# A times V behind the scores in every round, and an output regroup issued by three queues, in an eight-core attention block

### What is the reference?

```python
def modulated_linear(x, s, aff_w, aff_b, w, b):
    style = s @ aff_w.T + aff_b
    w_mod = w[None, :, :] * style[:, None, :]
    demod = jax.lax.rsqrt(jnp.sum(w_mod * w_mod, axis=2) + EPS)
    w_mod = w_mod * demod[:, :, None]
    return jnp.einsum('bni,boi->bno', x, w_mod) + b
# x (32, 512, 512), s (32, 256); H = 16 heads, D = 32
kx = modulated_linear(x, s, k_aff_w, k_aff_b, k_w, k_b).reshape(B, N, H, D)
q = k = v = kx
A = softmax(einsum('bnhd,bnjd->bnhj', q, k) / sqrt(D))
out = einsum('bnhj,bnjd->bnhd', A, v).reshape(B, N, F)
return x + modulated_linear(out, s, o_aff_w, o_aff_b, o_w, o_b)
```

### What was edited?

`AV_FIRST` goes from two rounds to all that have a round before them: `attention(r - 1)` stands behind the scores and value transposes and ahead of both projections. The low halves of outputs move from the middle of the next round (ahead of its first `turn`) to the end of their own round. The 16 DMAs of each output regroup are dealt to SyncE (8), ScalarE (4, new) and GpSimd (4), where SyncE had 10 in two parts and GpSimd 6; on SyncE they are no longer parted by a `diagonal`, and both parts of `regroup_k(3)` now stand ahead of `diagonal(5)`. On ScalarE `attention_out` moves ahead of the copies of projections, and the bias additions go to other rounds, at their ends.

```diff
-BIASES = {3: 0, 4: 1, 6: 2}
-AV_FIRST = (4, 6)
+BIASES = {1: [(0, 0), (0, 1), (0, 2), (0, 3)], 4: [(1, 0), (1, 1)], 5: [(1, 2), (1, 3)],
+          6: [(2, 0), (2, 1)], 7: [(2, 2), (2, 3)]}
+AV_FIRST = (1, 2, 3, 4, 5, 6, 7)
...
-        OF_POOL = REGROUP[4::2]
-        OF_SP = [hg for hg in REGROUP if hg not in OF_POOL]
+        OF_SP, OF_ACT, OF_POOL = REGROUP[0::2], REGROUP[1::4], REGROUP[3::4]
...
             regroup_k(2, 1)
-            regroup_out(0, slice(0, 4))
+            regroup_out(0)
             diagonal(4)
-            regroup_out(0, slice(4, 10))
-            diagonal(5)
             for part in range(2):
                 regroup_k(3, part)
-            regroup_out(1, slice(0, 5))
+            diagonal(5)
+            regroup_out(1)
             diagonal(6)
-            regroup_out(1, slice(5, 10))
             diagonal(7)
             for c in range(C):
                 store(0, c)
-            regroup_out(2, slice(0, 10))
+            regroup_out(2)
...
+            def regroup_out(b):
+
+                act.wait_ge(s["ot_ready"], Q * b + Q)
+                if b == 0:
+                    act.wait_ge(kt_landed[2], len(K_SP) * DMA)
+                    act.wait_ge(kt_pool[2], len(K_POOL) * DMA)
+                else:
+                    act.wait_ge(s["split_lo"], C * (B - 1 + b))
+                for hh, g in OF_ACT:
+                    oc_dma(act, b, hh, g).then_inc(oc_of_act[b], DMA)
...
+                if r in AV_FIRST:
+                    attention_out(r - 1, 0)
+                    attention_out(r - 1, 1)
+                if r in (2, 4, 6):
+                    regroup_out(r // 2 - 1)
                 if FILLS[r][0] < FIRST_O:
                     project_out(FILLS[r][0])
-                if r > 0:
+                if r > 0 and r not in AV_FIRST:
                     attention_out(r - 1, 0)
                     attention_out(r - 1, 1)
-                if r in BIASES:
-                    for c in range(C if r == 3 else 2):
-                        add_bias(BIASES[r], c)
                 if FILLS[r][1] < FIRST_O:
                     project_out(FILLS[r][1])
-                if r in BIASES and r != 3:
-                    for c in range(2, C):
-                        add_bias(BIASES[r], c)
                 if r in SPLITS:
                     for i in range(C):
                         split_out(SPLITS[r][1], i)
+                for b, c in BIASES.get(r, []):
+                    add_bias(b, c)
...
                 mask_inverses(r)
-                if r - 1 in SPLITS:
-                    for i in range(C):
-                        split_low(*SPLITS[r - 1], i)
                 turn(2 * r)
...
                 turn(2 * r + 1)
                 if FILLS[r][0] >= FIRST_O:
                     finish(FILLS[r][0])
-            for i in range(C):
-                split_low(*SPLITS[ROUNDS - 1], i)
+                if r in SPLITS:
+                    for i in range(C):
+                        split_low(*SPLITS[r], i)
...
                 normalize(2 * r + 1)
+                if r in (2, 4, 6):
+                    regroup_out(r // 2 - 1)
                 for q in HEADS.get(r, []):
                     heads_together(q)
                 if r in (1, 3):
                     regroup_k(r // 2 + 2)
-                if r in (2, 4, 6):
-                    regroup_out(r // 2 - 1)
```

More of the change, by code:

```diff
@@ L169, in build @@
         oc_pool = sems("oc_pool", B + 1)
+        oc_of_act = sems("oc_of_act", B - 1)
         def bank_pair(name):
@@ L269, in diagonal @@
                     kd_dma(sp, r, g).then_inc(s["kd_landed"], DMA)
-            def regroup_out(b, part):
+            def regroup_out(b):
                 sp.wait_ge(s["ot_ready"], Q * b + Q)
@@ L278, in regroup_out @@
                     sp.wait_ge(s["split_lo"], C * (B - 1 + b))
-                for hh, g in OF_SP[part]:
+                for hh, g in OF_SP:
                     oc_dma(sp, b, hh, g).then_inc(oc_landed[b], DMA)
@@ L563, in split_out @@
                     act.wait_ge(oc_pool[b], len(OF_POOL) * DMA)
+                    act.wait_ge(oc_of_act[b], len(OF_ACT) * DMA)
                 split_high("o", b, i)
@@ L669, in attention_out @@
                     act.wait_ge(oc_pool[b - 2], len(OF_POOL) * DMA)
+                    act.wait_ge(oc_of_act[b - 2], len(OF_ACT) * DMA)
                 if b < B - 1:
```

### Where does the old version spend its time?

One profiled execution on the slowest core, in us unless ns is written; L12 is line 12 of the kernel. 1 busy time (PEld: TensorE's weight loads), 2 busy tenths in 40 slices (PEclk: granted clock), 3 DMA queues, 4 the chain that ended last, 5 costly groups with the idle time before them and its releaser, 6 DMA issues.

```text
span 177.5 us, 6940 instructions; the slowest of 8 cores (171.5 to 177.5 us)
## 1 busy us (share of the span) xinstructions
PE 159.3 (90%) x3106; PEld 130.4 (73%) x3106; DVE 102.5 (58%) x156; ACT 86.9 (49%) x141; POOL 91.4 (52%) x100
## 2 busy tenths in 40 slices
PE   7999899999999995999994379999559999899993
PEld 5878699776887974879773147878427877787992
DVE  2200059984765965645451995356997157839832
ACT  3113849219958184473876940075970039422300
POOL 8242007500067499687987697057376034399100
PEclk9999999969999999999999756999965999999999
DMA  5799900268539233742938505151655510154714
GB/s 124 182 322 292 331 29 4 47 220 114 218 76 225 62 90 75 195 113 63 236 83 213 139 9 162 36 132 40 172 187 142 157 63 0 35 147 138 280 63 176
DMA packets 13502, 23.90 MB, mean 135 GB/s; under 512 B 3088, under 2 KB 4336, under 8 KB 13472
## 3 DMA queue, kind: packets, MB, share of 16 engines
q1 hardware_dynamic: 11472, 20.12, 40.3%
q0 software_dynamic: 1760, 3.18, 6.9%
q10 hardware_dynamic: 240, 0.16, 0.3%
HBM read 7.72 MB, written 4.19 MB: 67 GB/s over the span
## 4 chain that ended last, share of the span: by engine, by line
PE 26%; issue 12%; DVE 11%; SPq 11%; POOL 8%; DMA 7%; ACT 7%; ACTq 0%; POOLq 0%; DVEq 0%
PE ps_p L430 17%; DVE split L764 9%; SPq L204 5%; SPq L208 4%; POOL prob L948 3%; PE ps_a L430 3%; ACT split L544 3%; DMA kd<-kt 2%; PE ps_s L445 2%; POOL kt_in L200 2%; ACT kt L583 2%; DMA kt_in<-ks 2%; DMA kt_in<-oc 2%; SPq L211 2%; POOL oc L208 2%
## 5 line engine op out<-in xcount | busy, mean ns | idle before, releaser
L430 PE MATMUL ps_p<-split,wo 128*128 128x512 f32 (+1 forms) x168 | 43.5, 414 | 9.3 <-DVE split L764 5.1
L430 PEld LDWEIGHTS ps_p<-split,wo 128*128 128x128 f32 x168 | 31.7, 214 | 18.8 <-DVE split L764 6.8
L948 POOL TENSOR_TENSOR prob<-ex,inv_quad 128x1024 f32<-128x1024 f32 x16 | 32.3, 2042 | 25.3 <-DVE inv_quad L841 25.3
L430 PE MATMUL ps_p<-split,wk 128*128 128x512 f32 x144 | 37.6, 414 | 0.0
L430 PEld LDWEIGHTS ps_p<-split,wk 128*128 128x128 f32 x144 | 27.4, 196 | 7.1 <-issue 0.8
L851 DVE STREAM_TRANSPOSE pt<-prob 128x1024 f32<-128x1024 f32 x16 | 19.7, 1237 | 15.9 <-POOL prob L948 15.9
L764 DVE SCALAR_TENSOR_TENSOR split<-oc,style,split 128x512 fp32r<-128x512 f32 (+1 forms) x20 | 22.2, 1169 | 1.1 <-ACT split L544 1.1
L652 ACT ACTIVATE ex<-ex 128x512 f32<-128x512 f32 x8 | 5.0, 630 | 35.1 <-DVE ex L826 35.1
L445 PEld LDWEIGHTS ps_s<-kd,kz 128*32 128x32 f32 x1024 | 14.7, 110 | 5.3 <-DMA kd<-kt 3.5
L674 ACT ACTIVATE ot<-ps_a 128x512 f32<-128x512 f32 x16 | 16.2, 1124 | 4.3 <-PE ps_a L477 4.3
L445 PE MATMUL ps_s<-kd,kz 128*32 128x64 f32 x1024 | 16.0, 220 | 2.2 <-DMA kd<-kt 2.2
(11 more groups left out here) (86 smaller groups left out, 209.4 us busy)
## 6 DMA issues: line engine op xcount, KB each, us to landing
kd<-kt SPq DMA_DIRECT2D x32, 128.0 KB, 2.9
out<-xs SPq DMA_DIRECT2D x16, 256.0 KB, 2.8
xs<-in_x SPq DMA_DIRECT2D x3, 1024.0 KB, 7.7
oc<-ot SPq DMA_DIRECT2D x30, 64.0 KB, 2.6
oc<-ot POOLq DMA_DIRECT2D x18, 64.0 KB, 2.4
ks<-in_k_w_t SPq DMA_DIRECT2D x4, 256.0 KB, 7.5
xs<-in_x SPq DMA_DIRECT2D x4, 256.0 KB, 7.7
oc<-in_o_w_t SPq DMA_DIRECT2D x1, 1024.0 KB, 14.5
```

The source lines that it names most:

```text
L430: last = nc.tensor.matmul(bank, w[:, a, i, P * c:P * c + P], moving, start=(i == 0 and a == d), stop=(i == C - 1 and a == 1))
L948: nc.gpsimd.tensor_tensor(prob[:, q % 2, :, :].rearrange("p n (k j) -> p n k j", j=H), ex[:, r % 2, :].rearrange("p (n j) -> p n j", j=H)[ ...
```

### How long did it take before?

| | before |
|---|---|
| median of 3 runs | 178.55 us (178.26 to 179.6) |
| profiled execution | 179.27 us; span of its slowest core 177.5 us |
| PE (TensorE) busy | 159.3 us, 90% |
| PE weight loads | 130.4 us, 73% |
| VectorE / ScalarE / GpSimd busy | 102.5 / 86.9 / 91.4 us |
| chain that ended last, by engine | PE 26%, issue 12%, DVE 11%, SyncE's queue 11%, POOL 8% |
| `kd<-kt`, SyncE's queue | 32 DMAs, 2.9 us from issue to landing |
| `prob<-ex,inv_quad` on POOL | 16 of 2042 ns |
| `pt<-prob` on DVE | 16 of 1237 ns |

### What did the forecast say?

The prediction took TensorE to bound the rounds, unevenly, with 18.3 us above their work in rounds 4 and 6. Removing that and adding 5 us of new waits gave about -13 us: 165.5 us, range 161.5 to 171 us.

### Did it help?

New time over old: 0.9504, so faster.

The changed kernel took 169.3 to 174.6 us in three of its four runs and 181.8 us in the fourth (median of all four 172.61 us); the kernel before, run beside it, took 179.07 us in the median. The ratio of undisturbed runs is 0.9504, with a 95% interval of 0.9377 to 0.9632: faster by about 5%, some 9 us.

What follows compares the result with a forecast made beforehand.

Steps and rivals of the forecast that it cites:

- The main cause: Rounds 3 and 5: low halves put at their end, behind the transposes, remove the pauses of rounds 4 and 6; -18.3 us.
- The gain to be had: Rounds 4 and 6, at 21.0 and 17.5 us against 10.1 us undisturbed, together hold 18.3 us above their work.
- almost whole: Rounds 4 and 6: both pauses at the first output projection, and the low clock behind them, go almost entirely; -18.3 us.
- A times V may catch the last transpose, about 1 us: Rounds 1 and 7: A times V, now earlier, may have to wait for the last transpose; about 1 us lost.
- The new waits on the SyncE queue: Regroup DMAs ahead of diagonal copies delay scores of round 4 by about 1.5 us, of round 5 by about 2.5 us.
- The sum: Whole kernel: -18.3 us gained plus 5 us of new waits, about -13 us, giving 165.5 us.
- the likeliest case: Whole kernel: predicted time of 165.5 us; chance 0.93 of being faster by over 1%.
- The way to the other side: Every round: softmax chain stops A times V about 2.5 us, clock falls, gain is lost; about 181 us; slower: chance 0.04.

### Why the time fell, and why by less than forecast

**The main cause, as forecast.** The kernel is faster because the low halves of the output operands are computed right behind the transposes of their own round, ahead of the next round's softmax work. With this one move made alone on the kernel before, the time was 0.9546 of before (95% interval 0.9476 to 0.9616), against 0.9504 (0.9377 to 0.9632) for the whole change. With everything changed except this move, an undisturbed run took 179.2 us, like the kernel before. Before, TensorE stopped at the first output projection of rounds 4 and 6; those rounds took 18.6 and 17.5 us on the middle core (the median of the eight cores) and take 12.2 and 11.1 us now. On the slowest core of before, round 4, A times V ended at 95.9 us and the projection began at 99.99 us, when the first low half, begun at 99.14 us and 0.74 us long, was there; the profile calls the wait "issue", but the program makes TensorE wait for that low half. The next groups of three matmuls waited for the next low halves:

```profile
99.99 1.62 PE L430 MATMUL ps_p<-split,wo 128*128 128x512 f32 x3 [4.13 <-issue]
102.28 1.65 PE L430 MATMUL ps_p<-split,wo 128*128 128x512 f32 x3 [0.67 <-DVE split L764]
```

Two things made the stop costly. Four low halves took 6 to 7 us while GpSimd multiplied probabilities, and take 2.7 us where they stand now. And the granted clock fell to its lower level behind the idle time and came back only towards the end of the projections (core 7, round 4: 0.50 from 96 to 106 us). About half of what the two rounds had too much was this clock and not waiting: on the middle core of before TensorE was idle for 4.4 and 3.9 us in them, and busy for 14.7 and 13.5 us at a mean clock of 0.74 and 0.80, where a round at 1.00 was busy for 10.1 us. Of the 8.0 us that the stretch from the first scores to those of the last round lost with the change, 6.0 us are shorter busy time (77.5 to 71.5 us) and only 2.2 us are less idle time (10.2 to 8.0 us), since new waits took the place of the old ones.

On the slow low halves the Trainium skill (SBUF — State Buffer, section "SBUF: two separate sides") says that VectorE and GpSimd share one pair of ports under an exclusive lock, which an operation of VectorE with two inputs in SBUF takes part in while GpSimd reads SBUF. The trace agrees: 2.7 us for four without GpSimd's multiplications, 6.1 and 6.9 us beside them, and GpSimd's two multiplications took 4.7 us then instead of 3.8 us (before, then after):

```profile
99.31 4.70 POOL L948 TENSOR_TENSOR prob<-ex,inv_quad 128x1024 f32<-128x1024 f32 x2 [2.84 <-DVE inv_quad L841]
...
105.50 3.82 POOL L959 TENSOR_TENSOR prob<-ex,inv_quad 128x1024 f32<-128x1024 f32 x2 [2.73 <-DVE inv_quad L854]
```

**The gain to be had: over-sized.** The prediction took 18.3 us above the work of rounds 4 and 6 from the slowest core, whose round 4 took 21.0 us. The middle core had 18.6 + 17.5 - 2 x 10.1 = 15.9 us. The metric is the slowest core, but which core that is changes from run to run: 2.4 us of the 18.3 were that core's bad luck.

**That the stops and the low clock behind them go "almost whole": so in kind, not in length.** No core waits for low halves at the first output projection any more, and the mean clock of rounds 4 and 6 is 1.00 on the middle core, but the two rounds still stand 2.1 and 1.0 us above 10.1 us.

**"A times V may catch the last transpose, about 1 us": the step that failed.** There was no such wait of note; what came was another, larger one. With scores, value transposes and A times V next to one another, TensorE pauses once inside A times V in most rounds: 6.2 us in total on the middle core, against 1.2 us before. The pauses don't stand where the program waits for data: in one of them the transposes had ended 3.9 us before A times V began. When 50 matmuls were added at the start of TensorE's program and nothing else moved, the pauses moved from after 26, 121, 87, 54, 19, 114 and 81 matmuls to after 104, 71, 37, 4, 97, 64 and 31: 50 earlier, or 50 earlier and one step of 127.5 on, each within one. So TensorE waits for its own program there. The three pieces are 264 matmuls in about 4.5 us, more than two such steps, where before a projection of 12 matmuls and 3 us stood between them in most rounds. With A times V put back behind the first projection in four of the seven rounds, the pauses of those four rounds were gone on every core. With A times V first in only two rounds, on TensorE and ScalarE, the stretch from the first scores to those of the last round was 2.5 us shorter (76.7 against 79.2 us, one execution of each). That is less than the 4.4 us of pauses it removed; part turned into waits for the diagonal copies.

Four of the 52 pauses in the profiled execution also cost clock. On its slowest core the pause of 1.89 us in round 3 was followed by 4 us at about half the clock (three stretches of 2 us, TensorE busy for 0.30, 2.00 and 2.00 us; the clock, third number from the end, is 1.00, 0.59 and 0.56):

```profile
88.00:90.00 2.00, 0.30 (x34) 0.29 (x34) 1.33 (x3) 2.00 (x4) 0.28 (x1) 1.00 0.35 96
90.00:92.00 2.00, 2.00 (x36) 1.62 (x14) 0.33 (x1) 1.72 (x3) 2.00 (x2) 0.59 0.90 201
92.00:94.00 2.00, 2.00 (x6) 1.54 (x6) 1.35 (x2) 0.41 (x1) 2.00 (x2) 0.56 0.34 76
```

That round took 13.9 us there and 12.0 us on the middle core. The same followed its pause of 1.97 us in round 7, and two pauses of core 1 (1.90 and 1.67 us), but not one of 1.93 us on core 3. At some 2 us each, the two on the slowest core are part of why this execution took 174.59 us and the undisturbed ones 169.26 and 170.63 us.

The queue table of the profile's page bears on it too; this is its line for the instructions, 24 packets and 0.39 MB, 16 KB each:

```profile
q8 instruction: 24, 0.39, 1.0%
```

The Trainium skill (Runtime: NRT & Kernel Launch, section on instruction fetch mechanics) says that each engine's instructions are refilled in blocks of 16 KiB, 256 instructions, by a queue of the engine's own, at a cost that is mostly hidden. The size agrees: 127.5 matmuls with a weight load each are 255 instructions, and TensorE's 3106 matmuls and 3106 weight loads would be an estimated 24.3 such blocks beside the 24 packets. The cost does not agree here, where 52 of 56 crossings inside A times V (seven on each of eight cores) show 0.2 to 2.0 us; the measurement decides.

**The new waits on the SyncE queue: one in kind and smaller, one absent.** In front of round 5's scores 2.5 us were forecast for the diagonal copy behind eight key regroups; 1.0 to 2.3 us were measured. In front of round 4's scores 1.5 us were forecast and no core waited, because TensorE itself arrived later, held up by its pauses. With A times V put back in its old place and the queues as changed, the wait was there on all eight cores, 0.6 to 2.0 us. The queues, order and biases together cost 1.8 us in the stretch (76.7 against 74.9 us for the low halves alone) and give 1.4 us back behind it (38.5 against 39.9 us from the last round's scores to the end), so that no cost of theirs shows in the times (167.88 to 171.09 against 168.96 to 170.83 us). Which of them does what is open: putting the fifth diagonal copy ahead of the key regroup removed one wait, and waits of 1.8 and 0.8 us came up at the next copy on the two cores that can be read.

**The sum.** Forecast: -18.3 + 5 = -13 us, 165.5 us. Measured on the middle core, in the same stretch: 15.9 us to be had; rounds 2 to 6 now stand 1.6, 1.8, 2.1, 1.1 and 1.0 us above what they took before, or, rounds 4 and 6, above 10.1 us: 7.6 us, which gives -8.3 us by the rounds and -8.0 us by the stretch (87.2 to 79.2 us). By the ratio of undisturbed runs it is -9 us. The direction and the mechanism of the gain were right and the undisturbed runs, 170 us, lie inside the range of 161.5 to 171 us (the median of all four, 172.61 us, does not), but the likeliest case was 4 to 5 us too low: some 2.4 us from reading the gain off the slowest core, some 2.6 us from the new waits, of which the largest was not the one named.

**The way to the other side** was that every round stops for 2.5 us in front of A times V because the softmax chain ends too late. Rounds 2 to 6 do lose 1 to 2 us each, and on two cores of the profiled execution the clock did fall behind a pause, but not for that reason: the transposes were in time.

**What is not settled.** The low halves alone had a stretch 4.3 us shorter than the whole change, yet its runs (168.96 to 170.83 us) are not measurably shorter than those of the whole change (169.26 and 170.63 us). From the last round's scores to the end it took 0.9 us longer (39.9 against 39.0 us). In its profile two cores began round 0 only at 51.7 and 52.0 us instead of 46 to 50 us, and one of them was the slowest. Stretches and ends are read from one execution of each kernel. Whether the rest of the change costs time in the median of many runs was not measured.

### What carries over to other kernels?

Ask of each operation that feeds the critical engine not only when its input is there but what its own engine, and the neighbour that slows it, do in front of it: moving four cheap operations in each of two rounds ahead of a softmax chain was worth the whole 9 us here. Count the clock with the wait: half of what the two stops cost was matmuls at the lower clock behind them. Before packing many short matmuls back to back, look for idle time marked "issue" at the same instruction count on all cores and away from the waits that the program has: here it marked the supply of the program, and longer work between the short pieces hid it. The mark alone is not enough, as the stop of 4.13 us for a low half bore it too. Size a gain on the median core, and check a bundle of changes part by part: here the rest of the bundle added nothing that the times show.

### What did the runs show that was not expected?

Tiny products don't stand in for the warm-up products at the start. The 34 products of 8 columns that replaced nine of 256 columns took 14.65 us (68 matmuls of 215 ns), not the 4 us of those they replaced:

```profile
6.37 14.65 PE L487 MATMUL ps_s<-ex 128*128 128x8 f32 x68
20.95 3.64 PE L406 MATMUL ps_p<-xs,kt_in 128*32 128x128 f32 x64
```

The 64 matmuls behind them took 3.64 us; in the changed kernel the same 64 took 2.2 us, and the next 64 took 1.95 us. The whole start became some 10 us longer. On three of the eight cores the profile shows why the pace was low: the granted clock stood near its lower level. Core 1, where the same 64 matmuls took the same 3.64 us, has 0.50 beside them:

```profile
17.83:21.47 3.64, 3.64 (x66) 3.04 (x65) 0.00 (x0) 0.00 (x0) 0.00 (x0) 0.50 0.94 351
```

Core 1's tiny products took 12.46 us at a mean clock of 0.60, though TensorE was busy all the time. On the other five cores, core 2 among them, the column shows 1.00 at the same pace, so in this stretch of these cores it does not tell the clock.
